# Two filter steps of TensorE run one image further behind, and the finished image is copied by VectorE

## The chip, the cores and the metric

The kernel runs on all eight cores of one Trainium2 chip. The 512 channels are split over the cores, 64 to each, and no core waits for another. The time is the device time of the slowest core, in microseconds (us). The kernel before took 906.07 us (median of three runs, 898.86 to 906.43).

## The reference, cut to what matters

```
x: (2, 512, 256, 256) f32
x = x + sin(W[:, 0] * xx + W[:, 1] * yy + b)          # one wave per channel
x = x + bias
x = upfirdn(x, 12 taps * 2, up=2)                      # along the columns, then along the rows: 512 x 512
x = leaky_relu(x, 0.2) * sqrt(2)
x = upfirdn(x, 12 taps, down=2)                        # along the columns, then along the rows: 256 x 256
```

All is f32. A filter along one axis is a product with a banded matrix, and that is how the kernel computes it.

## The kernel before, in words

A core has 64 channels with two images each, 128 images of 256 x 256, and takes them one after the other (m is the image, c = m // 2 its channel). An image goes through these steps:

- GpSimd adds the wave to the image: `x_sum` (L209), three buffers. The wave `f_sb` of a channel comes from VectorE, two pieces per channel: `f_part` (`f_first`, L312) when the first image of a pair runs, `f_sb` (`f_second`, L320) when the second runs.
- TensorE, `up_rows` (two parts, `up_rows_first` and `up_rows_second`, 8 recorded matmuls each): `x_sum` to `a_ps`. VectorE copies it to `a_sb` (`copy_a`, L329).
- TensorE, `up_cols` (32 matmuls): `a_sb` to `y_ps`. ScalarE applies the leaky step and the gain in two halves: `z` (`leaky`, L224), two buffers.
- TensorE, `down_rows` (64 matmuls): `z` to `p_ps0` (first half, 32) and `p_ps1` (second half, 32). VectorE copies both halves to `p_rows` (`copy_p`, L334).
- TensorE, `down_cols` (32 matmuls): `p_rows` to `p_ps1`, the same memory as the second half above. ScalarE copies the finished image to `o_out` (`copy_o`, L232).
- SyncE issues, per channel, one store of `o_out` (512 KB, L149), one load of `x_raw` (512 KB, L139) and one load of `f_rows` (256 KB, L144), in this order, each with a semaphore wait of its own.

The order on every engine is written out by hand. In a turn m of the loop TensorE issues `up_rows_first(m+1)`, `up_cols(m)`, `up_rows_second(m+1)`, `down_cols(m-1)`, `down_rows(m)`. The waits around the last two are these: `down_rows(m)` waits for both halves of `z` of image m, its second half waits until `copy_o(m-1)` has emptied `p_ps1`, and `down_cols(m-1)` waits for both `copy_p(m-1)`. All matmul instructions of the up steps carry line 364 and those of the down steps line 403, so they are told apart by their tiles: `p_ps<-down_band,z` is `down_rows`, `p_ps<-down_band,p_rows` is `down_cols`.

Of the kernel before, what the change touches and what calls it, by code (L numbers as in the profile page):

```python
# [9 lines left out]
def filtered_lrelu_kernel(nc, x, W, b, bias, up_filter, down_filter, out):  # L10
# [4 lines left out]
    C, BATCH, H, WID = x.shape  # L15
# [3 lines left out]
    IMAGES = BATCH * C  # L19
# [28 lines left out]
    with ctx:  # L48
        def sb(name, shape, dt=f32):
            return ctx.enter_context(nc.sbuf_tensor(name, shape, dt))  # L50

        def pb(name, shape):
            return ctx.enter_context(nc.psum_tensor(name, shape, f32))

        def sem(name):
            return ctx.enter_context(nc.semaphore(name))
# [28 lines left out]
        o_out = [sb(f"o_out{i}", [P, BATCH, HT, WID]) for i in range(2)]  # L85
# [9 lines left out]
        p_ps = [pb(f"p_ps{i}", [P, 2, H]) for i in range(2)]  # L95
# [14 lines left out]
        down_band_ready = sem("down_band_ready")  # L110
# [13 lines left out]
        o_made = sem("o_made")  # L124
        o_copied = sem("o_copied")
        o_stored = [sem(f"o_stored{i}") for i in range(2)]

        def reached(eng, s, count):
            if count > 0:
                eng.wait_ge(s, count)  # L130
# [81 lines left out]
        @block.scalar  # L212
        def _(act):
            act.wait_ge(angle_ready, 1)
            nc.scalar.activation(trig[:, :], angle[:, :], ACT.Sin).then_inc(trig_ready, 1)  # L215
            act.wait_ge(angle_rows_ready, 1)
            nc.scalar.activation(trig_rows[:, :, :, :].rearrange("p q t c -> p (q t c)"),  # L217
                                 angle_rows[:, :, :, :].rearrange("p q t c -> p (q t c)"), ACT.Sin).then_inc(trig_rows_ready, 1)

            def leaky(m, i):  # L220

                act.wait_ge(y_made, 2 * m + i + 1)  # L222
                reached(act, p_made, 2 * (m - 1))
                nc.scalar.activation(z[m % 2][:, 2 * i:2 * i + 2, :], y_ps[:, 2 * i:2 * i + 2, :], ACT.Prelu,  # L224
                                     scale=GAIN, alpha=SLOPE).then_inc(z_made, 1)

            def copy_o(m):
                c, n = divmod(m, BATCH)

                act.wait_ge(o_made, m + 1)  # L230
                reached(act, o_stored[c % 2], 16 * (c // 2))
                nc.scalar.copy(o_out[c % 2][:, n, :, :], p_ps[1][:, :, :]).then_inc(o_copied, 1)  # L232

            for m in range(IMAGES):
                leaky(m, 0)
                leaky(m, 1)
                if m >= 1:
                    copy_o(m - 1)
            copy_o(IMAGES - 1)

        @block.vector
        def _(dve):
            done = [0]

            def chain(instruction):
                done[0] += 1
                instruction.then_inc(setup_step, 1)
                dve.wait_ge(setup_step, done[0])
# [28 lines left out]
            def band_of_up():  # L277
                dve.wait_ge(up_taps_loaded, 16)
                chain(nc.vector.tensor_scalar(up_taps[:, :], up_taps[:, :], 2.0, None, ALU.mult))
                dve.wait_ge(masks_made, 5)  # L280
                for tap in range(TAPS):
                    diagonal = up_ones[:, TAPS - 1 - tap:TAPS - 1 - tap + UPW]
                    if tap == 0:
                        chain(nc.vector.tensor_scalar(up_band[:, :], diagonal, up_taps[:, 0:1], None, ALU.mult))
                    else:
                        step = nc.vector.scalar_tensor_tensor(up_band[:, :], diagonal, up_taps[:, tap:tap + 1],  # L286
                                                              up_band[:, :], ALU.mult, ALU.add)
                        if tap < TAPS - 1:
                            chain(step)
                        else:  # L290
                            step.then_inc(up_band_ready, 1)
# [16 lines left out]
            def f_first(c):  # L308
                dve.wait_ge(f_rows_loaded[c % 2], 16 * (c // 2) + 16)
                reached(dve, f_made, c)  # L310
                for t in range(HT):
                    last = nc.vector.tensor_scalar(f_part[:, t, :], f_rows[c % 2][:, 0, :], trig_rows[:, 0, t, c:c + 1],  # L312
                                                   bias_wide[:, c:c + 1], ALU.mult, ALU.add)
                last.then_inc(f_part_made, 1)
# [10 lines left out]
            def copy_a(m):  # L325

                dve.wait_ge(a_made, m + 1)
                reached(dve, y_made, 2 * (m - 1))
                nc.vector.tensor_copy(a_sb[m % 2][:, :, :], a_ps[:, :, :]).then_inc(a_copied, 1)  # L329

            def copy_p(m, i):
                dve.wait_ge(p_made, 2 * m + i + 1)
                reached(dve, o_made, m - 1)
                nc.vector.tensor_copy(p_rows[m % 2][:, 2 * i:2 * i + 2, :], p_ps[i][:, :, :]).then_inc(p_copied, 1)  # L334

            band_of_up()
            dve.wait_ge(trig_rows_ready, 1)
            f_first(0)
# [5 lines left out]
            for m in range(IMAGES):  # L344
                c, n = divmod(m, BATCH)
                if m + 1 < IMAGES:
                    copy_a(m + 1)
                if c + 2 < C:
                    if n == 0:
                        f_first(c + 2)  # L350
                    else:
                        f_second(c + 2)
                copy_p(m, 0)
                copy_p(m, 1)

        @block.tensor
        def _(pe):
# [24 lines left out]
            def up_rows_second(m):  # L382
                pe.wait_ge(a_half, m + 1)
                up_round(a_ps[:, 1, :], a_ps[:, 0, :], x_sum[m % SUMS], cols_of(1), cols_of(0), False).then_inc(a_made, 1)
# [23 lines left out]
            def down_rows(m):  # L408

                pe.wait_ge(z_made, 2 * m + 2)  # L410
                reached(pe, p_copied, 2 * m)
                down_product(p_ps[0], (0, 1), z[m % 2]).then_inc(p_made, 1)
                reached(pe, o_copied, m)
                down_product(p_ps[1], (2, 3), z[m % 2]).then_inc(p_made, 1)

            def down_cols(m):
                pe.wait_ge(p_copied, 2 * m + 2)
                down_product(p_ps[1], range(HT), p_rows[m % 2]).then_inc(o_made, 1)
# [4 lines left out]
            for m in range(IMAGES):  # L423
                if m + 1 < IMAGES:
                    up_rows_first(m + 1)
                up_cols(m)
                if m + 1 < IMAGES:
                    up_rows_second(m + 1)
                if m >= 1:
                    down_cols(m - 1)  # L430
                else:
                    pe.wait_ge(down_band_ready, 1)
                down_rows(m)
            down_cols(IMAGES - 1)


# [32 lines left out]
```

## Time and profile before

| what | value |
|---|---|
| median of the runs | 906.07 us (898.86 to 906.43) |
| the profiled execution | 909.8 us; slowest core's span 908.3 us |
| spans of the eight cores | 881.3 to 908.3 us |
| TensorE matmul busy | 808.9 us, 89% |
| VectorE busy | 440.3 us, 48% |
| ScalarE busy | 324.9 us, 36% |
| GpSimd busy | 161.9 us, 18% |
| mean of the 16 DMA engines, bulk queue | 38.7% |

The rows quoted below come from the slowest core (core 0) unless their group says otherwise. The number before an operation in a timeline is its start, counted from the start of the span, and the number after it how long the group of instructions took. A bracket holds the idle time of the engine before it and what ended that. Matmul ends are modelled, so intervals on TensorE are best taken from start to start.

### The profile page before, as it was taken

Reading aid. Unit: us, or ns where it says so; the run is one execution under the profiler, and the core shown is the slowest. Engines: PE = TensorE matmul, PEld = TensorE weight load, DVE = VectorE, ACT = ScalarE, POOL = GpSimd, SP = SyncE. Lnnn points to the kernel's source line nnn. Section 1 sums busy time; section 2 is a strip of 40 time slices with the busy share of each in tenths; the row PEclk is TensorE's granted clock in tenths of the full one; section 3 lists DMA queues with packets and bytes.
Section 4 is the critical chain, followed back from the end, with each engine's and each line's share of the span. In section 5 each row is a group of like instructions: output and inputs, shape, how many; then the busy total and the mean of one; then the engine's idle time right before and its main releaser. Section 6 shows DMA issues by size and latency. Waiting matters only on the chain.

```text
span 908.3 us, 42125 instructions; the slowest of 8 cores (881.3 to 908.3 us)
## 1 busy us (share of the span) xinstructions
PE 808.9 (89%) x18432; PEld 767.0 (84%) x18432; DVE 440.3 (48%) x683; ACT 324.9 (36%) x387; POOL 161.9 (18%) x139
## 2 busy tenths in 40 slices
PE   0698887999898998998999999999999999999997
PEld 0698887889888988887989898989898998989896
DVE  5544443544544454443454545554554545454542
ACT  0133332434333333333343434343434343333333
POOL 1212121211212212111122122212221221122110
PEclk9999999999999999899999999999999999999999
DMA  3343536445434445343434333443344333433211
GB/s 103 73 114 70 114 69 109 73 107 118 86 92 86 100 112 88 92 100 80 117 77 113 109 110 81 115 111 101 90 113 113 95 97 111 115 86 105 84 49 48
DMA packets 86195, 86.86 MB, mean 96 GB/s; under 512 B 3840, under 2 KB 86016, under 8 KB 86016
## 3 DMA queue, kind: packets, MB, share of 16 engines
q1 hardware_dynamic: 86016, 84.17, 38.7%
q8 instruction: 149, 2.44, 1.2%
q14 instruction: 30, 0.25, 0.1%
HBM read 50.48 MB, written 33.69 MB: 93 GB/s over the span
## 4 chain that ended last, share of the span: by engine, by line
PE 62%; ACT 19%; issue 15%; DMA 2%; DVE 1%; ACTq 1%; SPq 0%; DVEq 0%
PE p_ps L403 31%; PE y_ps L364 21%; ACT z L224 19%; PE a_ps L364 10%; DMA f_rows<-trig_dram 1%; DVE down_band L301 1%; ACTq L130 0%; DMA w_cols<-in_W_dram 0%; ACTq L222 0%; DMA trig_dram<-trig 0%; DVE f_part L312 0%; ACT L215 0%; DVE a_sb L329 0%; DVE f_sb L320 0%; DVE p_rows L334 0%
## 5 line engine op out<-in xcount | busy, mean ns | idle before, releaser
L224 ACT ACTIVATE z<-y_ps 128x1024 f32<-128x1024 f32 x256 | 248.1, 1021 | 553.1 <-PE y_ps L364 553.1
L403 PE MATMUL p_ps<-down_band,z 128*64 128x67 f32 (+1 forms) x8192 | 278.6, 226 | 65.7 <-ACT z L224 42.9
L403 PEld LDWEIGHTS p_ps<-down_band,z 128*64 128x64 f32 x8192 | 262.4, 138 | 81.7 <-issue 81.6
L329 DVE COPY a_sb<-a_ps 128x1024 f32<-128x1024 f32 x128 | 156.7, 1225 | 298.5 <-PE a_ps L364 298.5
L209 POOL TENSOR_TENSOR x_sum<-x_raw,f_sb 128x512 f32<-128x512 f32 x128 | 160.0, 1271 | 714.3 <-DVE f_sb L320 714.3
L364 PE MATMUL y_ps<-up_band,a_sb 64*128 64x133 f32 (+1 forms) x4096 | 262.9, 278 | 0.0
L364 PEld LDWEIGHTS y_ps<-up_band,a_sb 64*128 64x128 f32 x4096 | 252.5, 190 | 0.1
L334 DVE COPY p_rows<-p_ps 128x512 f32<-128x512 f32 x256 | 177.0, 692 | 152.0 <-PE p_ps L403 152.0
L364 PE MATMUL a_ps<-up_band,x_sum 64*128 64x133 f32 (+1 forms) x2048 | 178.0, 292 | 28.6 <-POOL x_sum L209 23.5
L364 PEld LDWEIGHTS a_ps<-up_band,x_sum 64*128 64x128 f32 x2048 | 142.0, 190 | 38.1 <-issue 29.1
L403 PE MATMUL p_ps<-down_band,p_rows 128*64 128x67 f32 (+1 forms) x4096 | 150.3, 226 | 1.0 <-DVE p_rows L334 1.0
L403 PEld LDWEIGHTS p_ps<-down_band,p_rows 128*64 128x64 f32 x4096 | 132.4, 137 | 17.2 <-issue 1.1
L232 ACT COPY o_out<-p_ps 128x512 f32<-128x512 f32 x128 | 75.0, 586 | 16.2 <-PE p_ps L403 6.4
L320 DVE SCALAR_TENSOR_TENSOR f_sb<-f_rows,trig_rows,f_part 128x256 f32<-128x256 f32 x128 | 55.8, 477 | 0.2
L312 DVE TENSOR_SCALAR f_part<-f_rows,trig_rows,bias_wide 128x256 f32<-128x256 f32 x128 | 46.6, 407 | 1.7 <-DMA f_rows<-trig_dram 1.7
L301 DVE SCALAR_TENSOR_TENSOR down_band<-down_ones,down_taps,down_band 128x72 f32<-128x72 f32 x11 | 5.0, 455 | 1.1
L286 DVE SCALAR_TENSOR_TENSOR up_band<-up_ones,up_taps,up_band 128x138 f32<-128x138 f32 x11 | 4.0, 363 | 1.6 <-DVE up_band L286 0.5
L215 ACT ACT_TABLE_LOAD x1 | 1.3, 1283 | 7.5 <-DVE angle L255 7.5
L264 DVE TENSOR_SCALAR phase<-coord,w_cols,cols_offset 128x256 f32<-128x256 f32 x1 | 0.4, 412 | 2.7 <-DMA w_cols<-in_W_dram 2.7
L217 ACT ACTIVATE trig_rows<-angle_rows 128x256 f32<-128x256 f32 x1 | 0.4, 416 | 3.2 <-DVE angle_rows L255 3.2
L269 DVE SCALAR_TENSOR_TENSOR phase_rows<-w_wide,coord_rows,b_wide 128x64 f32<-128x64 f32 x2 | 0.5, 282 | 1.8 <-DMA bias_wide<-in_bias_dram 1.8
L258 DVE MEMSET cols_offset<- 64x1 f32 x2 | 0.1, 59 | 1.2 <-PEq L443 1.1
(27 smaller groups left out, 7.6 us busy)
## 6 DMA issues: line engine op xcount, KB each, us to landing
x_raw<-in_x_dram SPq DMA_DIRECT2D x64, 512.0 KB, 5.6
out_dram<-o_out SPq DMA_DIRECT2D x64, 512.0 KB, 3.9
f_rows<-trig_dram SPq DMA_DIRECT2D x64, 256.0 KB, 5.4
trig_dram<-trig SPq DMA_DIRECT2D x1, 128.0 KB, 1.7
w_wide<-in_W_dram SPq DMA_DIRECT2D x1, 64.0 KB, 5.1
w_cols<-in_W_dram SPq DMA_DIRECT2D x2, 0.5 KB, 2.5
b_wide<-in_b_dram SPq DMA_DIRECT2D x1, 32.0 KB, 5.1
bias_wide<-in_bias_dram SPq DMA_DIRECT2D x1, 32.0 KB, 5.3
```

Source lines behind the costliest of these rows:

```text
L209: nc.gpsimd.tensor_tensor(x_sum[m % SUMS][:, :, :], x_raw[c % X_BUFFERS][:, n, :, :], f_sb[c % 2][:, :, :], ALU.add).then_inc(x_summed, 1)
L215: nc.scalar.activation(trig[:, :], angle[:, :], ACT.Sin).then_inc(trig_ready, 1)
L224: nc.scalar.activation(z[m % 2][:, 2 * i:2 * i + 2, :], y_ps[:, 2 * i:2 * i + 2, :], ACT.Prelu, scale=GAIN, alpha=SLOPE).then_inc(z_made, 1)
L232: nc.scalar.copy(o_out[c % 2][:, n, :, :], p_ps[1][:, :, :]).then_inc(o_copied, 1)
L286: step = nc.vector.scalar_tensor_tensor(up_band[:, :], diagonal, up_taps[:, tap:tap + 1], up_band[:, :], ALU.mult, ALU.add)
L301: step = nc.vector.scalar_tensor_tensor(down_band[:, :], diagonal, down_taps[:, tap:tap + 1], down_band[:, :], ALU.mult, ALU.add)
L312: last = nc.vector.tensor_scalar(f_part[:, t, :], f_rows[c % 2][:, 0, :], trig_rows[:, 0, t, c:c + 1], bias_wide[:, c:c + 1], ALU.mult, AL ...
L320: last = nc.vector.scalar_tensor_tensor(f_sb[c % 2][:, t, :], f_rows[c % 2][:, 1, :], trig_rows[:, 1, t, c:c + 1], f_part[:, t, :], ALU.mu ...
L329: nc.vector.tensor_copy(a_sb[m % 2][:, :, :], a_ps[:, :, :]).then_inc(a_copied, 1)
L334: nc.vector.tensor_copy(p_rows[m % 2][:, 2 * i:2 * i + 2, :], p_ps[i][:, :, :]).then_inc(p_copied, 1)
L364: return nc.tensor.matmul(bank[:, lo:hi], data[rows, g // 2, cols], up_band[rows, start:start + hi - lo], start=first, stop=True, skip_gro ...
L403: last = nc.tensor.matmul(bank[half * HALF:(half + 1) * HALF, j, lo:hi], data[:, k, col:col + HALF], down_band[:, start:start + hi - lo], ...
```

## The change

`down_rows` and `down_cols` each run one image later in TensorE's order: turn m now issues `down_cols(m-2)` and `down_rows(m-1)`. The first turn has neither; behind the loop stand `down_cols(126)`, `down_rows(127)` and `down_cols(127)`. The copy of the finished image leaves ScalarE and goes to VectorE, where `copy_o(m-2)` stands between `copy_a(m+1)` and the wave of a later channel. `copy_p` takes image m-1. No buffer is added and no instruction but that copy changes its kind.

```diff
@@ scalar @@
-            def copy_o(m):
-                c, n = divmod(m, BATCH)
-
-                act.wait_ge(o_made, m + 1)
-                reached(act, o_stored[c % 2], 16 * (c // 2))
-                nc.scalar.copy(o_out[c % 2][:, n, :, :], p_ps[1][:, :, :]).then_inc(o_copied, 1)
-
             for m in range(IMAGES):
                 leaky(m, 0)
                 leaky(m, 1)
-                if m >= 1:
-                    copy_o(m - 1)
-            copy_o(IMAGES - 1)
@@ vector @@
+            def copy_o(m):
+                c, n = divmod(m, BATCH)
+
+                dve.wait_ge(o_made, m + 1)
+                reached(dve, o_stored[c % 2], 16 * (c // 2))
+                nc.vector.tensor_copy(o_out[c % 2][:, n, :, :], p_ps[1][:, :, :]).then_inc(o_copied, 1)
+
...
                 if m + 1 < IMAGES:
                     copy_a(m + 1)
+                if m >= 2:
+                    copy_o(m - 2)
                 if c + 2 < C:
...
-                copy_p(m, 0)
-                copy_p(m, 1)
+                if m >= 1:
+                    copy_p(m - 1, 0)
+                    copy_p(m - 1, 1)
+            copy_o(IMAGES - 2)
+            copy_p(IMAGES - 1, 0)
+            copy_p(IMAGES - 1, 1)
+            copy_o(IMAGES - 1)
@@ tensor @@
                 up_cols(m)
                 if m + 1 < IMAGES:
                     up_rows_second(m + 1)
+                if m >= 2:
+                    down_cols(m - 2)
+                if m == 1:
+                    pe.wait_ge(down_band_ready, 1)
                 if m >= 1:
-                    down_cols(m - 1)
-                else:
-                    pe.wait_ge(down_band_ready, 1)
-                down_rows(m)
+                    down_rows(m - 1)
+            down_cols(IMAGES - 2)
+            down_rows(IMAGES - 1)
             down_cols(IMAGES - 1)
```

Below, the order on TensorE in turn m = 3, before: the end of `up_rows_second(4)`, `down_cols(2)` and `down_rows(3)`. The digit behind a tile is its buffer, m % 2 for `z` and `p_rows`.

```order
L364 MATMUL a_ps<-up_band,x_sum1 128x133
L403 MATMUL p_ps1<-down_band,p_rows0 64x67 [waits p_copied]
L403 MATMUL p_ps1<-down_band,p_rows0 64x67 x3
L403 MATMUL p_ps1<-down_band,p_rows0 64x70 x8
L403 MATMUL p_ps1<-down_band,p_rows0 64x67 x4
L403 MATMUL p_ps0<-down_band,z1 64x67 [waits z_made,p_copied]
L403 MATMUL p_ps0<-down_band,z1 64x67 x3
L403 MATMUL p_ps0<-down_band,z1 64x70 x8
L403 MATMUL p_ps0<-down_band,z1 64x67 x4
L403 MATMUL p_ps1<-down_band,z1 64x67 [waits o_copied]
```

And in the changed kernel in the same turn:

```order
L368 MATMUL a_ps<-up_band,x_sum1 128x133
L407 MATMUL p_ps1<-down_band,p_rows1 64x67 [waits p_copied]
L407 MATMUL p_ps1<-down_band,p_rows1 64x67 x3
L407 MATMUL p_ps1<-down_band,p_rows1 64x70 x8
L407 MATMUL p_ps1<-down_band,p_rows1 64x67 x4
L407 MATMUL p_ps0<-down_band,z0 64x67 [waits z_made,p_copied]
L407 MATMUL p_ps0<-down_band,z0 64x67 x3
L407 MATMUL p_ps0<-down_band,z0 64x70 x8
L407 MATMUL p_ps0<-down_band,z0 64x67 x4
L407 MATMUL p_ps1<-down_band,z0 64x67 [waits o_copied]
```

The blocks and their waits stand in the same places; what moved is the image they work on, `p_rows1` of image 1 in place of `p_rows0` of image 2, and `z0` of image 2 in place of `z1` of image 3. The recorded tables count each of these matmuls twice, 32 for a block of 16.

VectorE in turn m = 4, in which it makes `f_part`, before:

```order
L329 COPY a_sb1<-a_ps 128x1024 [waits a_made,y_made]
L312 TENSOR_SCALAR f_part<-f_rows0,trig_rows,bias_wide 128x256 [waits f_rows_loaded0,f_made]
L312 TENSOR_SCALAR f_part<-f_rows0,trig_rows,bias_wide 128x256
L334 COPY p_rows0<-p_ps0 128x512 [waits p_made,o_made]
L334 COPY p_rows0<-p_ps1 128x512 [waits p_made,o_made]
```

And in the changed kernel in the same turn:

```order
L319 COPY a_sb1<-a_ps 128x1024 [waits a_made,y_made]
L331 COPY o_out1<-p_ps1 128x512 [waits o_made]
L302 TENSOR_SCALAR f_part<-f_rows0,trig_rows,bias_wide 128x256 [waits f_rows_loaded0,f_made]
L302 TENSOR_SCALAR f_part<-f_rows0,trig_rows,bias_wide 128x256
L324 COPY p_rows1<-p_ps0 128x512 [waits p_made,o_made]
L324 COPY p_rows1<-p_ps1 128x512 [waits p_made,o_made]
```

The copy to `o_out` now stands behind `copy_a` and ahead of the wave and of both `copy_p`.

## Rows read from the trace of the kernel before

**Rows 1.** Spans and mean granted TensorE clock of the cores.

```profile
core 0: 908.3 us, clock 0.989
...
core 5: 881.3 us, clock 0.999
```

**Rows 2.** TensorE's timeline, the first block of two turns in a row: start, length, operation, idle before.

```profile
601.38 0.73 PE L364 MATMUL a_ps<-up_band,x_sum 64*128 64x133 f32 x8
...
607.91 0.73 PE L364 MATMUL a_ps<-up_band,x_sum 64*128 64x133 f32 x8
```

**Rows 3.** Waits of TensorE: total us, times, longest us.

```profile
PE p_ps L403 <- ACT z L224: 42.9, 125, 1.0
PE p_ps L403 <- issue: 22.5, 13, 4.9
```

**Rows 4.** Timeline of one turn, all engines.

```profile
440.22 1.94 ACT L224 ACTIVATE z<-y_ps 128x1024 f32<-128x1024 f32 x2 [3.92 <-PE y_ps L364]
440.91 1.18 PE L403 MATMUL p_ps<-down_band,p_rows 128*64 128x67 f32 x32
441.16 1.23 DVE L329 COPY a_sb<-a_ps 128x1024 f32<-128x1024 f32 x1 [2.29 <-PE a_ps L364]
442.24 0.58 ACT L232 COPY o_out<-p_ps 128x512 f32<-128x512 f32 x1
442.31 0.87 DVE L320 SCALAR_TENSOR_TENSOR f_sb<-f_rows,trig_rows,f_part 128x256 f32<-128x256 f32 x2
442.41 2.13 PE L403 MATMUL p_ps<-down_band,z 128*64 128x67 f32 x64 [0.33 <-ACT z L224]
443.76 0.69 DVE L334 COPY p_rows<-p_ps 128x512 f32<-128x512 f32 x1 [0.58 <-PE p_ps L403]
444.47 0.39 PE L364 MATMUL a_ps<-up_band,x_sum 64*128 64x133 f32 x2
```

**Rows 5.** Timeline of the end, behind the last turn.

```profile
899.91 2.13 PE L403 MATMUL p_ps<-down_band,z 128*64 128x67 f32 x64 [0.79 <-ACT z L224]
902.21 0.69 DVE L334 COPY p_rows<-p_ps 128x512 f32<-128x512 f32 x1 [0.26 <-PE p_ps L403]
903.05 1.17 PE L403 MATMUL p_ps<-down_band,p_rows 128*64 128x67 f32 x32 [1.01 <-DVE p_rows L334]
```

**Rows 6.** Timeline around a break of the stream inside a `down_rows`.

```profile
413.40 1.17 PE L403 MATMUL p_ps<-down_band,z 128*64 128x67 f32 x31 [0.19 <-issue]
414.51 0.39 PE L364 MATMUL a_ps<-up_band,x_sum 64*128 64x133 f32 x2
```

**Rows 7.** Timeline of the start.

```profile
36.39 1.22 DVE L329 COPY a_sb<-a_ps 128x1024 f32<-128x1024 f32 x1 [5.37 <-PE a_ps L364]
37.32 2.13 PE L403 MATMUL p_ps<-down_band,z 128*64 128x67 f32 x64 [1.04 <-ACT z L224]
39.38 0.73 PE L364 MATMUL a_ps<-up_band,x_sum 64*128 64x133 f32 x8
```

**Rows 8.** Windows: PE, PEld, DVE, ACT, POOL busy (x), PEclk, DMA share, GB/s.

```profile
444.50:446.00 1.50, 1.50 (x28) 1.50 (x28) 0.69 (x1) 0.00 (x0) 1.38 (x2) 1.00 0.42 87
446.00:447.50 1.50, 1.50 (x30) 1.38 (x27) 0.00 (x0) 0.75 (x1) 0.00 (x0) 1.00 0.29 84
...
450.50:452.00 1.50, 1.50 (x37) 1.43 (x34) 1.24 (x2) 0.00 (x0) 0.00 (x0) 1.00 1.03 313
452.00:453.50 1.50, 1.50 (x30) 1.50 (x28) 0.03 (x1) 0.13 (x1) 0.00 (x0) 1.00 0.80 236
```

**Rows 9.** Windows around the longest break of TensorE's stream.

```profile
151.00:152.50 1.50, 0.00 (x0) 0.00 (x0) 0.00 (x0) 0.00 (x0) 0.00 (x0) 1.00 0.97 60
155.50:157.00 1.50, 1.50 (x14) 1.50 (x16) 0.69 (x1) 0.00 (x0) 0.00 (x0) 0.50 0.10 34
```

**Rows 10.** DMA queue that carries instructions: packets, MB, share.

```profile
q8 instruction: 149, 2.44, 1.2%
```

**Rows 11.** Waits of TensorE on core 5.

```profile
PE p_ps L403 <- issue: 3.8, 8, 1.1
```

## The prediction, made before the changed kernel had run

> **What bounds the kernel now.** I read the list of cores first: spans run from 881.3 to 908.3 us, and the longer a core's span, the lower its mean clock, 0.999 against 0.989 [rows 1]. So there are two things to explain, a common length and what makes some cores longer. The table of engines gives the common part: TensorE's matmuls are busy for 808.9 of 908.3 us, VectorE for 440.3, ScalarE for 324.9. TensorE's own timeline shows a steady turn of 607.91 - 601.38 = 6.53 us [rows 2]; 128 of these are 836 us, and with the start and the end that is nearly the whole span of core 5. The list of waits names what TensorE loses inside the turns: 42.9 us in 125 waits for `z`, about one a turn, and on the slowest core 22.5 us in 13 breaks that no semaphore explains ("issue") [rows 3]. Core 5 has 3.8 us of those in 8 breaks [rows 11]. That is what sets the slowest core apart.
>
> One turn in the timeline shows the wait for `z` [rows 4]. I count from the start of `down_cols`, 440.91. ScalarE ends `z` at 442.16, +1.25, and `down_rows` starts at +1.50 (0.25 from an end on ScalarE to TensorE). Its 64 matmuls take 2.06 from start to start (444.47 - 442.41), so a block of 32 takes 1.03. `down_cols` has 32 and is issued by +1.03. From start to start TensorE thus loses 1.50 - 1.03 = 0.47 us a turn; the 0.33 in the bracket is less, since it counts from the modelled end.
>
> **The change, part by part.**
>
> *The wait for `z` goes.* `down_rows(m-1)` reads what ScalarE finished a turn ago, and `up_cols(m)` needs `y_ps` empty, which ScalarE's end at +1.25 of the turn before gives 2.3 us before its turn comes. Likewise `down_cols(m-2)` waits for copies that end near +4.3 of the turn before. Alone this is worth 0.47 x 126 = 59 us.
>
> *What is late next.* The second half of `down_rows` writes `p_ps1`, and must wait until the image that `down_cols` has just put there is copied out. Before, ScalarE started that copy at +1.33 and took 0.58, done at +1.91, while the second half came at 1.50 + 1.03 = +2.53: hidden. Now the second half could come at 2 x 1.03 = +2.06, half a microsecond earlier, and the copy is VectorE's, behind `copy_a`. `copy_a` starts at +0.25 and takes 1.23; the next operation of VectorE starts at 442.31, +1.40 [rows 4]. `copy_o` starts there (its data was there for ScalarE at +1.33). No row shows this copy on VectorE; the nearest is `copy_p`, the same 128x512 f32 from the same memory, 0.69 us [rows 4]. It ends at +2.09. From an end on VectorE to TensorE the end of the program shows 903.05 - 902.90 = 0.15 [rows 5], so the second half starts at +2.24 and TensorE waits 0.18. At worst the signal takes the 0.25 of ScalarE's (+2.34, a wait of 0.28). At best the copy is out in ScalarE's 0.58 and the wait is 0.07.
>
> *The turn.* From the second half to the next block I have two rows: half of 2.06, 1.03, in an unbroken stream, and 414.51 - 413.40 = 1.11 for 31 matmuls behind a break [rows 6]. I take 1.07, nearer neither. The next block then starts at +3.31 instead of 444.47 - 440.91 = +3.56: 0.25 us less, and by the two rows 0.29 or 0.21. With the slower signal as well it is 0.11, with the quicker copy 0.40. Over 126 turns I take 31 us less (between 14 and 50).
>
> *Other work of VectorE.* The copy adds 128 x 0.69 = 88 us to 440.3. A turn of it is then 1.23 + 0.69 + 0.87 + 1.38 = 4.2 us of 6.28, and the copies to `p_rows` end at about +4.3, two microseconds before `down_cols` wants them. Cost nothing, with that cover. ScalarE loses 128 x 0.58 = 74 us of work; once nobody waits for `z`, that is worth nothing. GpSimd's sum starts 0.69 later and feeds an image two turns ahead.
>
> *Start and end.* At the start `down_rows(0)` no longer fills the gap: TensorE waits for `copy_a(1)`, 36.39 + 1.22 + 0.15 = 37.76, where before it had its 2.06 of `down_rows(0)` from 37.32 to 39.38 [rows 7]. That is +0.4. At the end the wait of 0.79 for `z` goes, and a new one for `copy_p` of 0.26 + 0.69 + 0.15 = 1.1 comes [rows 5]; a last wait for `copy_o` and its slower copy add 0.3. Together +1.0.
>
> *Transfers.* Before, SyncE issued store and load of a channel in one turn, held for `copy_o`, and `f_rows` in the next, held for `f_sb`. Now `copy_o` and `f_sb` follow each other on VectorE in the same turn, so all three transfers come within about a microsecond. Store and load hold the 16 engines at 1.03 and 0.80 for 3 us, 2.7 us of all of them; `f_rows` takes (0.42 + 0.29) x 1.5 = 1.1 us [rows 8]. The burst grows by about a third. Data has time (each load is wanted turns later), instructions may not. The longest break of TensorE lies in a stretch where the DMA engines are 0.97 busy and TensorE does nothing, and the clock behind it is granted at 0.50, the 1.2 GHz level [rows 9]. The instruction queue moved 149 packets, 2.44 MB [rows 10], 16 KB each, one per 247 matmul and weight-load records. I read the breaks as instructions that arrive late behind a burst. Between core 0 and core 5 this makes 27 us [rows 1]. A third more of it is +8; the bounds are 0 (f_rows comes behind the rest and delays no one) and +27 (each burst hits twice as often).
>
> Here the Trainium skill speaks otherwise. Its page "Runtime: NRT & Kernel Launch", section "Instruction fetch mechanics", says that an engine's instructions are streamed in blocks of 16 KiB and that crossing a block is mostly hidden. The packets agree in size; by the rule there is no such term, and the result would be 8 us lower. The trace disagrees on the hiding, if the breaks are what I take them for.
>
> *Sum.* 909.8 - 31 + 1 + 8 = 887.8 for an execution like the profiled one. That one lies 3.7 above the median of 906.07, so the median comes to **884 us**.
>
> **Rivals.**
>
> *A, the bursts eat the gain.* Place: the second half of `down_rows` in every other turn, where the transfers are issued. For it: 13 breaks on core 0 already, 1.7 us each, and a burst a third longer. Against it: core 5 has the same bursts and loses 3.8 us. The gain is gone when the slowest core gets 30 us more of breaks, 17 further ones in 64 bursts; slower by over 1% (above 915) needs some 38 us, 23 further breaks, about one burst in three. If every second burst broke the stream, 19 more breaks would give 884 - 8 + 19 x 1.7 = 908; if every one did, 51 more give 963. Chance 0.18, a third of it above 915.
>
> *B, the new wait is hidden.* `copy_o` ends before TensorE gets there, and the full 59 us are won: 906 - 59 + 1 + 8 = 856, or 848 without more breaks. For it: only 0.18 us separate the two. Against it: VectorE cannot start before `copy_a` is through, and all terms of the 2.24 have rows. Chance 0.10.
>
> *C, one wait takes the place of the other.* The copy behind `copy_a` takes 0.3 us longer than its rows, as by a wait that I don't see, and the second half starts at +2.53 as before: 906 + 1 + 0 to 8 = 907 to 915. The chance is 0.03.
>
> *D, the clock.* A denser stream on eight cores makes the chip hold TensorE below the full level. The rows speak against it: the mean granted clock is 0.989 to 1.000 on all cores [rows 1], with the 2.4 GHz level wherever the stream is unbroken. All of the program at the level seen behind the break would be twice 128 x 6.0, over 1500 us; anything between is slower. Chance 0.01. "TensorE: Matmul & The Clock Gate" of the Trainium skill, section "Seeing it yourself", has a limiter that takes a die to 13/16 of the clock once three of its cores run dense matmuls; an estimate by that page is 906 x 16/13, over 1100 us. The trace, with eight cores busy at 89%, does not agree that it must come.
>
> **How the numbers follow.** My forecast (the shorter wait on `copy_o`, breaks that grow by no more than 20 us) has 0.68. The time is its own, 884, not a mean. Its own range is 860 to 897: nearly 50 us less and no more breaks at one end (906 - 50 + 1 = 857), 31 less and 20 us more of breaks at the other (906 - 31 + 1 + 20 = 896). The range to hold the time 8 times in 10 reaches into rival A above and toward B below: **860 to 905**. This kernel's measurement tells about 1% from no change. Faster by over 1% (below 897) is the forecast and B, 0.78; within 1% is two thirds of A with C, 0.15; slower is the rest of A with D and the tail of C, 0.07.
>
> **What would show it.** In the new profile the wait of TensorE for ACT `z` should be gone, and a wait on VectorE's `o_out`, some 125 times, each start 0.2 us late, should stand in its place; the turn should be 6.28 us. 6.0 means B, 6.5 means C. In the chain ScalarE should nearly vanish and VectorE appear with `a_sb` and `o_out`. The copy to `o_out` on VectorE should take 0.69. The issue breaks tell about A: 13 and 22.5 us on the slowest core is no change, 20 or more with 40 us is A. What would make the prediction wrong is above all the size of those breaks, which vary from core to core, and a turn that is 0.1 us off, for that alone is 13 us.

## The result, and the profile after

| | before | changed |
|---|---|---|
| median | 906.25 us (4 runs, 898.86 to 908.31) | 1013.57 us (4 runs, 983.5 to 1063.79) |
| profiled execution | 909.8 us | 983.5 us |
| spans of the cores | 881.3 to 908.3 us | 920.9 to 982.0 us |

The changed kernel is slower: ratio 1.089, 95% interval 1.0786 to 1.0995. In the longer executions, the profiled one among them, the cores of one die (here 0 to 3) run longer at a lower clock than the others, so the ratio rests on the two in which both dies agree (985.4 and 985.54 us), and cores 4 to 7 are read beside core 2 where it matters. The forecast was 884, the range 860 to 905.

The cores first, beside [rows 1]. It is not one core alone that is longer: all are, and the mean granted clock has fallen on each:

```profile
core 0: 956.3 us, clock 0.973
core 1: 949.1 us, clock 0.978
core 2: 982.0 us, clock 0.955
...
core 4: 920.9 us, clock 0.988
```

The page's table of engines and the group of the moved copy:

```profile
PE 845.1 (86%) x18432; PEld 799.3 (81%) x18432; DVE 509.5 (52%) x811; ACT 250.8 (26%) x259; POOL 161.6 (16%) x139
...
L331 DVE COPY o_out<-p_ps 128x512 f32<-128x512 f32 x128 | 87.5, 683 | 15.8 <-PE p_ps L407 12.5
```

TensorE has the same 18432 matmuls and is busy for 845 us against 808.9, though it does the same work: part of it ran at a lower clock. The list of TensorE's waits, beside [rows 3] (total us, times, longest us):

```profile
PE p_ps L407 <- issue: 37.3, 26, 4.6
PE a_ps L368 <- issue: 32.0, 12, 5.7
...
PE y_ps L368 <- issue: 16.7, 7, 6.1
...
PE p_ps L407 <- DVE o_out L331: 5.8, 14, 0.5
```

The wait for `z` is gone from the list. In its place stand breaks that no semaphore explains: 37.3 + 32.0 + 16.7 = 86.0 us in 45 breaks, where before core 0 had 22.5 in 13, and now in the up steps too. Cores 4 to 7 have 49 to 71 us each, where before they had 4 to 13. Now one undisturbed turn, beside [rows 4]:

```profile
460.75 1.17 PE L407 MATMUL p_ps<-down_band,p_rows 128*64 128x67 f32 x32
461.00 1.22 DVE L319 COPY a_sb<-a_ps 128x1024 f32<-128x1024 f32 x1 [2.29 <-PE a_ps L368]
461.75 2.39 PE L407 MATMUL p_ps<-down_band,z 128*64 128x67 f32 x64
462.15 0.68 DVE L331 COPY o_out<-p_ps 128x512 f32<-128x512 f32 x1
462.94 1.06 PEld L407 LDWEIGHTS p_ps<-down_band,z 128*64 128x64 f32 x32 [0.20 <-issue]
```

`down_rows` follows `down_cols` at once (+1.00 for +1.50), the copy runs from +1.40 to +2.08, the second half of `down_rows` loads its first weights at +2.19, and the next block starts at +3.33 (464.08, the first line of the next view). The forecast had +1.40, +2.09, +2.24 and +3.31. The steady turn is 6.30 us, 6.28 were forecast.

So the gain is there, turn by turn, and lost elsewhere. Two stretches of the timeline, right behind the undisturbed turn, show where:

```profile
464.08 0.38 PE L368 MATMUL a_ps<-up_band,x_sum 64*128 64x133 f32 x1
466.64 0.61 PE L368 MATMUL a_ps<-up_band,x_sum 64*128 64x133 f32 x6 [2.19 <-issue]
...
467.11 3.67 PE L368 MATMUL y_ps<-up_band,a_sb 64*128 64x133 f32 x30
```

The three transfers are now issued within a microsecond:

```profile
456.60 0.38 SPq L149 DMA_DIRECT2D out_dram<-o_out  x1
457.07 0.46 SPq L139 DMA_DIRECT2D x_raw<-in_x_dram  x1
457.62 0.99 SPq L144 DMA_DIRECT2D f_rows<-trig_dram  x1
```

The windows around it (PE, PEld, DVE, ACT, POOL busy (x), PEclk, DMA share, GB/s) begin 1.1 us behind the store issued at 456.60:

```profile
457.70:459.20 1.50, 1.50 (x29) 1.43 (x27) 0.91 (x2) 0.00 (x0) 1.50 (x2) 1.00 1.03 298
459.20:460.70 1.50, 1.50 (x29) 1.42 (x26) 0.00 (x0) 0.64 (x1) 0.82 (x1) 1.00 0.93 279
460.70:462.20 1.50, 1.50 (x51) 1.45 (x50) 1.20 (x2) 1.30 (x2) 0.00 (x0) 1.00 1.10 188
462.20:463.70 1.50, 1.41 (x48) 1.29 (x44) 1.50 (x5) 0.00 (x0) 0.00 (x0) 1.00 0.57 40
463.70:465.20 1.50, 0.75 (x16) 0.60 (x13) 1.06 (x2) 0.00 (x0) 0.00 (x0) 1.00 0.13 41
...
467.20:470.40 3.20, 3.20 (x34) 3.20 (x32) 0.00 (x0) 0.15 (x1) 0.00 (x0) 0.50 0.00 0
```

Read the DMA share beside [rows 8], behind whose last window the kernel before went on like this:

```profile
453.50:455.00 1.50, 1.50 (x42) 1.37 (x40) 0.68 (x1) 1.50 (x2) 0.00 (x0) 1.00 0.41 139
```

Before, it was 1.03, 0.80, 0.41 and over; now it is 1.03, 0.93, 1.10, 0.57, 0.13. In the fourth of these the engines are 0.57 busy while only 40 GB/s move; the second has 0.93 for 279 GB/s. TensorE stops within the last one (at 464.46), for 2.2 us, and then the granted clock is 0.50, the 1.2 GHz level, for the whole `up_cols`: 3.3 us for work that takes 1.8. The instruction queue's packets fit: in this trace one starts at 454.82 and the next only at 464.44, just as TensorE stops, where the usual distance is 5.9 us (queue q8 of the page, 16 KB a packet). On the slowest core 20 of the distances exceed 9 us; in the kernel before 2 did. The low clock goes with the stops: between start and end the eight cores have 84 stretches at 0.50, and ahead of each of them TensorE's stream had just stopped.

The transfer's own row tells the same. `f_rows` was loaded in 5.4 us (median, from issue to landing) and now takes 7.8:

```profile
f_rows<-trig_dram SPq DMA_DIRECT2D x64, 256.0 KB, 7.8
```

An account of the two slowest cores closes to 5 us. The shorter turns give 126 x 0.23 = 29 us less. Breaks add 86.0 - 22.5 = 63.5. The clock was short by (1 - 0.955) x 982 = 44 us of time, before by (1 - 0.989) x 908 = 10: 34 more. Sum +68.5; the spans differ by 982.0 - 908.3 = 73.7.

### The profile page after: what moved, and what is told of

It reads as the page before. It is cut to its first block, busy times and chain, and to the rows that moved or that the text cites. A ratio compares the mean times of both kernels' runs of the same rounds, so it can differ in the third digit from the quotient of the medians.

```text
span 982.0 us, 42125 instructions; the slowest of 8 cores (920.9 to 982.0 us)
## 1 busy us (share of the span) xinstructions
PE 845.1 (86%) x18432; PEld 799.3 (81%) x18432; DVE 509.5 (52%) x811; ACT 250.8 (26%) x259; POOL 161.6 (16%) x139
## 4 chain that ended last, share of the span: by engine, by line
PE 83%; issue 11%; DVE 4%; DMA 1%; ACT 0%; DVEq 0%; SPq 0%; ACTq 0%
PE p_ps L407 41%; PE y_ps L368 27%; PE a_ps L368 16%; DVE a_sb L319 1%; DVE o_out L331 1%; DMA f_rows<-trig_dram 1%; DVE down_band L291 0%; DMA w_cols<-in_W_dram 0%; DMA trig_dram<-trig 0%; DVE f_part L302 0%; DVE p_rows L324 0%; ACT L215 0%; DVE f_sb L310 0%; DVEq L130 0%; SPq L154 0%
## 5 line engine op out<-in xcount | busy, mean ns | idle before, releaser
L407 PE MATMUL p_ps<-down_band,z 128*64 128x67 f32 (+1 forms) x8192 | 300.9, 226 | 48.6 <-issue 34.1
L407 PEld LDWEIGHTS p_ps<-down_band,z 128*64 128x64 f32 x8192 | 274.4, 138 | 64.0 <-issue 63.6
L368 PE MATMUL y_ps<-up_band,a_sb 64*128 64x133 f32 (+1 forms) x4096 | 285.2, 292 | 16.7 <-issue 16.7
L368 PEld LDWEIGHTS y_ps<-up_band,a_sb 64*128 64x128 f32 x4096 | 273.3, 202 | 23.2 <-issue 23.1
L368 PE MATMUL a_ps<-up_band,x_sum 64*128 64x138 f32 (+1 forms) x2048 | 189.1, 300 | 62.0 <-issue 32.0
L324 DVE COPY p_rows<-p_ps 128x512 f32<-128x512 f32 x256 | 176.1, 688 | 63.5 <-PE p_ps L407 57.8
L368 PEld LDWEIGHTS a_ps<-up_band,x_sum 64*128 64x128 f32 x2048 | 151.1, 196 | 68.8 <-issue 59.9
L407 PE MATMUL p_ps<-down_band,p_rows 128*64 128x67 f32 (+1 forms) x4096 | 155.3, 229 | 5.4 <-issue 3.2
L407 PEld LDWEIGHTS p_ps<-down_band,p_rows 128*64 128x64 f32 x4096 | 136.7, 139 | 22.5 <-issue 7.3
L331 DVE COPY o_out<-p_ps 128x512 f32<-128x512 f32 x128 | 87.5, 683 | 15.8 <-PE p_ps L407 12.5
```

The lines of the kernel that those rows point to most:

```text
L331: nc.vector.tensor_copy(o_out[c % 2][:, n, :, :], p_ps[1][:, :, :]).then_inc(o_copied, 1)
L368: return nc.tensor.matmul(bank[:, lo:hi], data[rows, g // 2, cols], up_band[rows, start:start + hi - lo], start=first, stop=True, skip_gro ...
L407: last = nc.tensor.matmul(bank[half * HALF:(half + 1) * HALF, j, lo:hi], data[:, k, col:col + HALF], down_band[:, start:start + hi - lo], ...
```

## The experiments

Three theories stood against each other. The *burst*: the change brought the load of `f_rows` into the same turn as store and load of `x`, the DMA engines are then held without a pause for longer than TensorE's instructions in stock last, and the stream breaks. *Density*: a shorter turn uses instructions up faster, and the old burst suffices. *Place*: the burst now meets another part of TensorE's program. "Breaks" in the table is the sum of TensorE's idle time put down to issue, the mean of the eight cores and the value of the core with the most. Turns are those of undisturbed stretches. Breaks come from one profiled execution of each kernel, medians from all.

| kernel | median us (before beside it) | turn us | breaks us: mean, most |
|---|---|---|---|
| before | 906.25 | 6.53 | 12, 22.5 |
| changed | 1013.57 (906.25) | 6.30 | 67, 86 |
| f_later | 894.3 (903.7) | 6.30 | 22, 30 |
| f_half_turn_later | 913.49 (913.25) | 6.30 | 26, 31 |
| before_f_joined | 984.68 (903.7) | 6.53 | 60, 87 |
| copy_on_scalar | 987.2 (903.7) | 6.14 | 77, 105 |
| later_even_turn | 900.6 (900.68) | 6.30 | 26, 36 |
| f_later_slow_turn | 912.94 (913.25) | 6.53 | 12, 20 |
| extra_x_joined | 905.5 (901.35) | 6.30 | 33, 36 |
| no_reload | 856.02 (900.68) | 6.30 | 0, 0 |
| before_spread | 884.77 (900.68) | 6.53 | 3, 5.5 |
| spread | 872.57 (903.7) | 6.30 | 9, 15 |
| scalar_spread | 849.37 (900.68) | 6.14 | 10, 15 |
| scalar_spread_apart | 850.29 (901.35) | 6.14 | 9, 12.5 |

**f_later: the changed kernel without the joined transfer.**

```diff
 def load_f_rows(c):
     reached(sp, f_made, c - 1)
+    if c >= 4:
+        sp.wait_ge(p_made, 4 * c - 13)
```

> The changed kernel, with each load of f_rows held back by one more wait (for the first half of down_rows one turn later), so that it comes one turn behind store and load, as in the kernel before. Theory 1 (the burst of three transfers together makes TensorE's instructions late): the breaks of TensorE's stream fall back to about those of before (10 to 15 a core, 10 to 25 us) and the time to 870 to 890 us. Theory 2 (the denser stream uses instructions up faster, so the same burst of store and load costs more, whatever f_rows does): the breaks stay at 50 or more a core and the time within 2% of the changed kernel's, 965 to 1010. Theory 3 (where in TensorE's program the burst falls decides, since each channel now meets it in the odd turn): as theory 2, the time stays.

Measured: 894.3 us, ratio to before 0.9883 (0.9771 to 0.9995). One wait on SyncE takes off about 90 us against the changed kernel's shorter executions (983.5 to 985.5). The windows behind a store are short again (columns as above):

```profile
449.00:450.50 1.50, 1.50 (x30) 1.43 (x27) 0.94 (x2) 0.00 (x0) 1.50 (x2) 1.00 1.02 307
450.50:452.00 1.50, 1.50 (x30) 1.45 (x26) 0.00 (x0) 0.62 (x1) 0.84 (x1) 1.00 0.83 132
452.00:453.50 1.50, 1.50 (x51) 1.43 (x49) 1.17 (x1) 1.32 (x2) 0.00 (x0) 1.00 0.59 176
453.50:455.00 1.50, 1.06 (x36) 0.95 (x34) 1.25 (x4) 0.00 (x0) 0.00 (x0) 1.00 0.20 66
```

The time lies between the two theories, 4 us above the range of the first and far below the second's. Breaks fell from 67 to 22 us a core, not to 12. The joined load is the main cause; something smaller is left.

**before_f_joined: the old kernel with nothing but the joined transfer** (SyncE's order alone is changed).

```diff
+load_x(X_BUFFERS)
 for c in range(C):
-    if c + X_BUFFERS < C:
-        load_x(c + X_BUFFERS)
-    if c + 3 < C:
-        load_f_rows(c + 3)
     if c >= 1:
         store(c - 1)
+    if c + X_BUFFERS + 1 < C:
+        load_x(c + X_BUFFERS + 1)
+    if c + 3 < C:
+        load_f_rows(c + 3)
```

> The kernel before, with nothing changed but SyncE's order: the load of f_rows is issued right behind the store and the load of x in the same turn. Theory 1: the turn stays 6.53 us but the breaks rise towards the changed kernel's, and the time to 940 to 990 us. Theory 2: the breaks stay near 13 on the slowest core, 900 to 912 us.

Measured: 984.68 us, 957.49 in the shortest execution, where the kernel before had 896.87; in the waits of its core 1 the breaks stand beside the old wait for `z`:

```profile
PE p_ps L404 <- ACT z L225: 38.6, 114, 0.8
PE y_ps L365 <- issue: 26.5, 9, 6.7
...
PE p_ps L404 <- issue: 23.8, 19, 3.9
```

The first theory's range held. All engines but SyncE have the orders of the old kernel, so neither TensorE's order nor the copy's engine is needed for the loss.

**copy_on_scalar: the changed kernel, the copy back on ScalarE** (the edit's part on ScalarE).

```diff
 for m in range(IMAGES):            # ScalarE
     leaky(m, 0)
     leaky(m, 1)
+    if m >= 2:
+        copy_o(m - 2)
```

> The changed kernel with the copy of the finished image back on ScalarE (behind both halves of z, as before), TensorE's order as changed. The steady turn should fall from 6.30 to about 6.03 us, since the copy ends at +1.91 and the second half of down_rows comes at +1.98. Theory 1: the three transfers still come together, within a shorter turn, so breaks as in the changed kernel, 50 to 65 a core, and 955 to 1000 us. Theory 2: more breaks than in the changed kernel, 980 us or more. A theory that the copy on VectorE is what costs: under 890 us.

Measured: 987.2 us, 969.12 in the shortest execution, turn 6.14 (6.03 expected; scalar_spread below shows what holds it). The copy on VectorE is not what costs; it costs 0.16 us a turn. Breaks rose to 77 us a core with the shorter turn, as density has it too; the time doesn't separate the first two theories.

**f_half_turn_later: how much delay it takes.** The wait of `load_f_rows` is `sp.wait_ge(y_made, 4 * c - 11)`.

> The changed kernel with f_rows held back by half a turn only (for the first half of up_cols, about 3.2 us behind the store). In the changed kernel it came 1.0 us behind the store (67 us of breaks on a core in the mean, 983 us), with a turn's delay 6.4 us behind it (22 us, 894 us). If f_rows hurts where it queues behind store and load on the engines, most of the gain is had by now, since these are 4.5 us long: 895 to 915 us. If what counts is how long the engines are taken without a pause, whatever the order, it stays long: 930 us or more.

Measured: 913.49 us beside 913.25 for the kernel before, with executions from 892.98 to 932.73 (before: 898.67 to 925.67), and 26 us of breaks. Most of the gain is had with half a turn. One burst of its core 6:

```profile
449.99 0.38 SPq L151 DMA_DIRECT2D out_dram<-o_out  x1
450.46 0.46 SPq L139 DMA_DIRECT2D x_raw<-in_x_dram  x1
453.38 0.36 SPq L146 DMA_DIRECT2D f_rows<-trig_dram  x1
```

The load is issued 3.4 us behind the store in place of 1.0, and this run speaks against the burst theory in its plain form, that the breaks come from how long the engines are held without a pause. From the packets, in the mean over the channels of this core, 7 to 8 of the 16 engines are busy here from 5 to 7.5 us behind the store, and they fall under 5 only at 8.0 us, exactly as in the changed kernel (there 7 to 11). Yet the breaks are 26 us and not 67. What differs is when the instruction packets start. Of some 1170 on the eight cores, 366 start 6 to 9 us behind a store in the changed kernel and 132 at 4 to 6 us; here it is the other way round, 179 and 366. In f_later it is 161 and 416, in before_f_joined 332 and 96. So the blocks come late where `f_rows` was queued along with store and `x`, and mostly in time where it was queued 2.4 us later, though the engines are busy as long. That a block waits for what stands queued ahead of it fits these numbers; no run shows the queues themselves.

**later_even_turn: place or density.**

```diff
 def store(c):
     sp.wait_ge(o_copied, 2 * c + 2)
+    sp.wait_ge(p_made, min(4 * c + 7, 2 * IMAGES))
...
+load_x(X_BUFFERS)
+load_f_rows(3)
 for c in range(C):
-    if c + X_BUFFERS < C:
-        load_x(c + X_BUFFERS)
-    if c + 3 < C:
-        load_f_rows(c + 3)
+    if c + 4 < C:
+        load_f_rows(c + 4)
     if c >= 1:
         store(c - 1)
+    if c + 4 < C:
+        load_x(c + 4)
```

> The changed kernel with f_rows on its own in the odd turn and with store and load of x held one more turn, so that every transfer meets TensorE in the turns in which the kernel before had it. The run with f_rows held back alone still had 27 to 47 breaks a core, 24 to 46 us, where the kernel before has 8 to 15 and 4 to 25. Theory D (the shorter turn uses up instructions faster, so the same burst breaks the stream more often): the breaks stay at 27 or more a core and the time at 885 to 900 us. Theory P (it was the place in the program that the burst meets): they fall to 8 to 15 a core and the time to 870 to 878 us.

Measured: 900.6 us, ratio 1.0004 (0.9967 to 1.0042), 26 us in 18 to 33 breaks a core; the time is just above theory D's range and far from P's. The turns in which the transfers fall are not what raised the breaks.

**f_later_slow_turn: density alone.** In the kernel f_later, `down_rows` waits longer than it has to:

```diff
 def down_rows(m):
-    pe.wait_ge(z_made, 2 * m + 2)
+    pe.wait_ge(z_made, min(2 * m + 4, 2 * IMAGES))
```

> The kernel with f_rows held back by a turn, and down_rows waits for the z of the next image too, which it doesn't need: TensorE keeps the changed order, but the turn should be 6.53 us again, as in the kernel before. If the shorter turn is what raised the breaks from 12 to 22 us a core (density), they fall back to 10 to 15 us and the time is 900 to 908 us. If it is the changed order (other instructions stand where the burst falls), they stay above 20 us, the slowest core above 28: 910 to 920 us.

Measured: turn 6.53, breaks 12 us a core in place of 22, ratio to before 1.0075 (1.0027 to 1.0123). The median of 912.94 us lies in the range of the order theory, the breaks in that of density. It stands beside 913.25 for the kernel before, which took 7 to 13 us longer here than in the other sets of runs, so I go by the breaks. Same order as f_later, same bursts, a longer turn, and the breaks are those of the old kernel. That is the density theory's share: 9 us a core, from one profiled execution of each kernel. Why the time is 0.75% above the kernel before, with the same turn and the same breaks, is open.

**extra_x_joined: bytes, or the sort of transfer.** In the kernel f_later, a second load of 256 KB of `x` into unused buffers:

```diff
+def load_extra(c):
+    reached(sp, extra_loaded[c % 2], 16 * ((c - 1) // 2))
+    sp.dma_start(extra[c % 2][:, :, :],
+                 x[c, 0, :, :].rearrange("(t p) w -> p t w", p=P)).then_inc(extra_loaded[c % 2], 16)
...
+                if c >= 1:
+                    load_extra(c)
```

> The kernel with f_rows held back by a turn (894 us, breaks of 24 to 46 us a core), plus 256 KB of x loaded a second time into buffers that nobody reads, right behind store and load: as many bytes as f_rows added to the burst, but plain rows and not one row sent to all partitions. If the bytes are what f_rows did to the burst (theory of bytes): breaks as in the changed kernel, 950 to 1000 us. If the sort of load is what hurts (one DRAM row read over and over, about 10 of 16 engines held for 4 us more): the extra bytes are gone after a microsecond and the time is 895 to 920 us.

Measured: 905.5 us beside 901.35, ratio 1.0023 (0.9976 to 1.0071). The same bytes as `f_rows` bring 12 us of breaks more than f_later, `f_rows` brings 45. From the packets of the traces, in the mean over the channels of the slowest core: 5.0 to 5.5 us behind the store 3.6 of the 16 engines are still busy in the kernel before, 9.7 with the extra load and 10.8 in the changed kernel; 6.5 to 7.0 us behind it 0.4, 1.9 and 8.3. What `f_rows` adds isn't its quarter of a megabyte but the sort of load that it is: behind the other two it leaves a tail of 3 us in which half the engines are held.

**no_reload: no burst but the store.**

```diff
 for c in range(C):
-    if c + X_BUFFERS < C:
-        load_x(c + X_BUFFERS)
-    if c + 3 < C:
-        load_f_rows(c + 3)
     if c >= 1:
         store(c - 1)
```

> The changed kernel without the loads of x and f_rows beyond the first buffers: the later channels compute on what lies there, so 3 of 4 x loads, all but two of the f_rows loads fall away; the stores stay. If breaks come from instruction blocks that wait behind bulk transfers, a burst of the store alone (about 2 us) gives hardly any: 0 to 4 breaks a core, turn 6.30 us, 848 to 856 us. If they come from the instruction stream as such (its density, TensorE's own queue), they stay at 30 or more and the time above 890 us.

Measured: 856.02 us, the cores within 4 us of each other at a clock of 0.998 or more, and no break in the list at all:

```profile
PE a_ps L363 <- POOL x_sum L204: 27.0, 1, 27.0
PE a_ps L363 <- DVE a_sb L314: 6.4, 2, 5.0
PE p_ps L402 <- DVE o_out L326: 6.4, 15, 0.4
PE p_ps L402 <- DVE p_rows L319: 2.0, 2, 1.0
```

The kernel leaves out 61 of the 64 loads of `x` and 62 of the 64 of `f_rows` (the expectation's "3 of 4" is a slip), and the later channels are computed from what lies in the buffers; the waits for those loads were cut to those of the first ones. Same instructions on TensorE, same turn: the breaks need the loads. It also gives the changed kernel's price without them.

**before_spread, spread: the same bytes in shorter bursts, one a turn.** `load_x` and `store` take one image, `load_f_row` one of the two rows, and SyncE's loop runs over images:

```diff
+for m in range(IMAGES + 2):        # + 1 in before_spread, with m - 1
+    if m >= 2:
+        store(m - 2)
+    if m + 8 < IMAGES:
+        load_x(m + 8)
+    k = m - 1
+    if k >= 0 and k // 2 + 4 < C:
+        load_f_row(k // 2 + 4, k % 2)
```

> The changed kernel with each transfer cut into its two images (f_rows into its two rows): store, load and wave row of 256, 256 and 128 KB in every turn in place of 512, 512 and 256 KB in every second. The same bytes. Theory 1: a burst of half the length is over before an instruction block is missed: hardly any breaks (under 5 us a core), turn 6.30, time 850 to 860 us. Theory 2 (density, whatever the bursts): breaks remain, above 900 us.

> The kernel before, unchanged in all engines' order, with its transfers cut in halves and issued in every turn (256, 256 and 128 KB). By the theory of bursts the turn stays 6.53 us and the breaks of the slowest core fall from 25 us to under 12: 885 to 893 us. If spreading helps by something else, as by the changed kernel's order, it stays at 900 to 910.

Measured: 872.57 us (ratio 0.9662, 0.9554 to 0.977) with the changed order, 884.77 us (0.9837, 0.9748 to 0.9926) with the old one, just under its range. The windows of spread, whose slowest core had its store issued at 445.56, show two short bursts where there was one long one:

```profile
440.00:441.50 1.50, 1.25 (x26) 1.29 (x24) 0.82 (x2) 0.00 (x0) 0.00 (x0) 1.00 0.90 277
441.50:443.00 1.50, 1.50 (x31) 1.50 (x29) 0.00 (x0) 0.28 (x1) 0.00 (x0) 1.00 0.70 114
443.00:444.50 1.50, 1.50 (x45) 1.37 (x43) 0.83 (x1) 1.50 (x2) 0.00 (x0) 1.00 0.17 29
444.50:446.00 1.50, 1.42 (x48) 1.30 (x44) 1.50 (x4) 0.16 (x1) 0.00 (x0) 1.00 0.00 0
446.00:447.50 1.50, 1.36 (x33) 1.15 (x31) 1.03 (x3) 0.00 (x0) 1.02 (x1) 1.00 0.78 193
```

Breaks did not go away with the changed order, as I had expected of it (9 us a core, at most 15), and the time is 13 us above the top of that range. With the old order they nearly did (3 us). The shorter burst falls in every turn, so a block of instructions meets one oftener; whether that is what is left, no run shows.

**scalar_spread, scalar_spread_apart: the best of both.** The copy on ScalarE and the spread transfers; in the second also the load of `x` half a turn behind the store, where it comes behind the wave row:

```diff
 if m + 8 < IMAGES:
+    sp.wait_ge(y_made, 2 * m + 3)
     load_x(m + 8)
```

> The changed kernel with the copy of the finished image back on ScalarE and with the spread transfers. The wait for that copy is gone, so a turn should take 6.03 us in place of 6.30: 128 x 0.27 = 35 us less than the spread kernel. By the theory that a denser stream breaks oftener, part of it comes back as breaks (20 to 35 us a core in place of 8 to 21): 840 to 855 us. If the turn stays 6.30, another wait than the copy set it: 866 to 880 us.

> The changed kernel with the copy on ScalarE and the transfers spread (849 us), and now the load of x half a turn behind the store (it waits for the first half of up_cols). The turn stays 6.14 us. If what is left of the breaks comes from store, load and wave row meeting in one burst, they fall under 6 us a core and the time to 830 to 840 us; if the load alone already makes an instruction block late, it stays at 845 to 855 us.

Measured: 849.37 us, ratio 0.9434 (0.9363 to 0.9506), and 850.29 us, ratio 0.9437 (0.9372 to 0.9502). The first is the fastest kernel of this study, 51 us under the kernel before in the same set of runs. Its turn is 6.14 and not the 6.03 expected; one turn of its timeline shows why:

```profile
444.60 1.18 PE L417 MATMUL p_ps<-down_band,p_rows 128*64 128x67 f32 x32
...
445.94 0.59 ACT L241 COPY o_out<-p_ps 128x512 f32<-128x512 f32 x1
```

The copy ends at 446.53, +1.93, just where the second half of `down_rows` could come; with the signal's way the second half starts at +2.06, a tenth late. Pulling load and store apart changed nothing, and the rest of the breaks stays with single transfers.

## Why the prediction was wrong, step by step

- *The wait for `z` goes*: right. It is not in the list of waits.
- *A shorter wait for `copy_o` takes its place*: right, and nearly in size. Copy from +1.40 to +2.08 (forecast 2.09), 0.683 us for 0.69. From start to start the first half of `down_rows` takes 0.98, not 1.03, so without the wait the second half would come at +1.98; it comes at +2.22, a wait of 0.24 for the 0.18 forecast. The list of waits shows only 14 of these, since it counts idle time from modelled ends, and most hide in them; from start to start all turns have it. I had forecast some 125 rows.
- *The turn*: right, 6.30 for 6.28. The kernel without reloads, 856.02 us, gives the sum without any breaks; mine without any is 884 - 8 = 876, less the breaks and low clock that core 0 already had, 22.5 + 10: about 844 us. That is 12 us low. Part of it is the turn (126 x 0.02 = 2.5); 3.7 comes from taking the breaks of the profiled execution, 909.8, off a sum that ends at the median, 906.07; and on the slowest core of no_reload the first `x_sum` comes at 27.0 us, in the kernel before at 23.5. The rest I have not split.
- *Other work of VectorE, start and end*: nothing in the profile after speaks against them, and copy_on_scalar shows that the copy's engine costs 0.16 us a turn (6.30 against 6.14).
- *Transfers*: this is the step that failed. I saw that the three would be issued within a microsecond, and that breaks are instructions that come late behind a burst; both are borne out. Its price, "+8, bounds 0 and +27", was the wrong term. Breaks and low clock on the slowest core came to 86 + 44 = 130 us against 32, so it was +98, over three times the upper bound.

How the term was mis-sized can be told in three parts. First, I took the load of `f_rows` for 1.1 us of all engines, from two windows, and scaled the old loss by it. Its packets alone hold the engines for 2.0 us each time (sum of the packets' times over 16 engines, mean of the channels in the kernel before), and joined to the others it keeps 8 to 13 of the 16 busy up to 7 us behind the store. Secondly, the loss isn't proportional to a burst's length; I scaled it so. Take the time behind the store from which fewer than 5 of the 16 engines are busy, in the mean over the channels: 4.5 us in spread, 5.0 in f_later, 6.0 in extra_x_joined, 8.0 in the changed kernel. The breaks of these four, all with a turn of 6.30, are 9, 22, 33 and 67 us a core: from 5.0 to 8.0 us the burst grows by 60% and the loss threefold, as if a stock of instructions covered the first microseconds. But this length is not the cause by itself: f_half_turn_later has the same 8.0 us and only 26 us of breaks, since there `f_rows` is queued later. The old burst lay near an edge, as I read it now: core 5 lost 3.8 us and core 0 22.5 with the same program, and I took that as an argument for robustness. Thirdly, a long break brings the half clock behind it, 34 of the 98 us. The 27 us between core 0 and core 5 held some 9 of it already, so the +8 had its part; Rival A's 1.7 us for a break had none.

*Rival A* is what came. I gave it 0.18, and a third of that to a result slower by over 1%. Its place was too narrow as well: breaks are in the up steps too (`y_ps` and `a_ps` have 48.7 of the 86 us), and not only in the second half of `down_rows`. Its arithmetic ("if every second burst broke the stream ... 908") used the old break of 1.7 us; the new ones are 86.0 / 45 = 1.9, and each has its clock on top. *B* did not come; with the copy on ScalarE it nearly did, at 6.14. *C* did not come. *D* did not come in its form: where the stream ran, the clock was full. But the clock did fall, behind breaks, and in no trace of this case to any level but 0.50.

The Trainium skill's page "Runtime: NRT & Kernel Launch", section "Instruction fetch mechanics", has block crossings mostly hidden. Here 86 us on one core were not, if the breaks are late blocks; with nearly all loads left out all were hidden, 0 us of breaks in no_reload. The Trainium skill's page "TensorE: Matmul & The Clock Gate", section "What's actually happening", names 1.2 GHz as the clock after idle; the window of 467.20 to 470.40 shows just that behind a break of 2.2 us. The limiter that the Trainium skill describes on the same page, section "Seeing it yourself", did not show: with 8 cores at work the granted clock was 1.00 in the unbroken windows, and no core of no_reload was below 0.998 in the mean.

What is shown and what is argued: that the joined load of `f_rows` makes the loss is shown both ways (taken from the changed kernel, added to the old one). That the breaks are late instruction blocks rests on when the instruction queue's packets start and on no_reload; no run changed the instructions themselves. That what counts is what was queued ahead of a block, and not how long the engines are busy, rests on f_half_turn_later alone. Why `f_rows` holds the engines so long is open. It reads one row of DRAM for all partitions, and a load from another layout wasn't tried. Open is also how much of spread's remaining 9 us is the number of bursts.

## What to carry to other kernels

When a change moves a wait on one engine, list the DMA issues that hang on it and ask which now fall together; one transfer too many in a burst cost more here than the removed wait had ever cost. Where TensorE's program is long and fully written out, treat its instruction stream as one more load on the DMA engines: idle time named "issue" that differs between cores with the same program is a warning that the bursts already reach the edge. Cut transfers small and issue them evenly before taking time out of the turn, or hold back the one that is too many: 2.4 us of delay took the breaks here from 67 to 26 us a core.

## What the runs showed of the hardware that I had not expected

- In the changed kernel TensorE's stream stopped for up to 6.1 us for nothing that a semaphore explains, and two blocks of its instructions came up to 12.9 us apart; without the reloads there was no such stop in 855 us.
- A load of 256 KB that sends one row to all 128 partitions kept about 10 of 16 DMA engines for some 3 us more behind two others, in one window at 40 GB/s; the same bytes of plain rows were over after 1 us.
- Issued 2.4 us later, the same load kept half of the engines busy just as long, to 8.0 us behind the store, and the breaks fell from 67 to 26 us a core.
- The share of busy DMA engines says little of what they move: 0.97 busy at 60 GB/s in one window [rows 9], 1.03 at 313 in another [rows 8].
- The signal of an end on ScalarE reaches TensorE no later than VectorE's: in scalar_spread the copy ends at +1.93 and the second half of `down_rows` starts at +2.06 in the undisturbed turns, 0.13 us later, where I had taken 0.25 from [rows 4].
